# Norm scales, router and gates of a graph attention plus mixture-of-experts layer for four token tiles at once, attention loop written out

**Trace summary.** One profiled execution on the slowest core, in us unless ns is written; L12 is line 12 of the kernel. 1 busy time (PEld: TensorE's weight loads), 2 busy tenths in 40 slices (PEclk: granted clock), 3 DMA queues, 4 the chain that ended last, 5 costly groups with the idle time before them and its releaser, 6 DMA issues. The chain is left out here.

```text
span 1076.0 us, 25444 instructions
## 1 busy us (share of the span) xinstructions
PE 959.2 (89%) x7566; PEld 801.2 (74%) x7567; DVE 850.9 (79%) x1531; ACT 622.7 (58%) x970; POOL 803.4 (75%) x910
## 2 busy tenths in 40 slices
PE   5949998999898988989998973999999999999994
PEld 4848887888787877878887862777777777777763
DVE  6859999999999999999999844667675757576753
ACT  3668877787878877878777722333434343433341
POOL 2223798888888989888888843388888878888753
PEclk9988999999999999999999995999999999999998
DMA  8165777877677776867687257773332223232321
GB/s 255 13 223 186 231 236 204 265 215 237 198 242 212 227 222 221 253 193 240 206 263 230 69 205 234 266 203 55 44 54 44 54 44 54 41 57 36 45 42 20
DMA packets 92202, 170.47 MB, mean 158 GB/s; under 512 B 19952, under 2 KB 69360, under 8 KB 83824
## 3 DMA queue, kind: packets, MB, share of 16 engines
q1 hardware_dynamic: 57296, 133.00, 37.5%
q0 software_dynamic: 24048, 26.23, 15.1%
q10 hardware_dynamic: 10800, 10.52, 3.3%
HBM read 136.91 MB, written 41.19 MB: 166 GB/s over the span
## 5 line engine op out<-in xcount | busy, mean ns | idle before, releaser
L720 PE MATMUL acc<-wh,pt_hi 128*128 128x256 f16 x768 | 210.8, 274 | 47.2 <-DVE pt_lo L1138 47.2
L995 ACT ACTIVATE hf<-tp,b_cols 128x256 f32<-128x256 f32 (+1 forms) x312 | 116.2, 459 | 187.6 <-PE tp L803 183.5
L721 PE MATMUL acc<-wh,pt_hi 128*128 128x256 f16 x768 | 210.1, 274 | 0.0
L722 PE MATMUL acc<-wh,pt_lo 128*128 128x256 f16 x768 | 210.1, 274 | 0.0
L560 POOL DMA_INDIRECT rows_dram<-rows,slot x64 | 169.3, 2646 | 38.4 <-POOL rows L552 25.5
L636 POOL DMA_INDIRECT out<-y_sb,yidx x71 | 118.0, 1662 | 89.7 <-DVE y_sb L1386 41.6
L817 PE MATMUL acc<-w_sb,h_hi 128*128 x568 | 171.1, 380 | 5.1 <-issue 3.8
L801 PE MATMUL tp<-x_hi,w_sb 128*128 128x256 f16 (+1 forms) x624 | 162.2, 265 | 2.5 <-DVE x_lo L1358 2.4
L803 PE MATMUL tp<-x_down,w_sb 128*128 128x256 f16 (+1 forms) x624 | 162.2, 265 | 0.0
L802 PE MATMUL tp<-x_lo,w_sb 128*128 128x256 f16 (+1 forms) x624 | 161.8, 264 | 0.0
L1125 DVE SCALAR_TENSOR_TENSOR sc<-t_row,s_col 128x2048 f32<-128x2048 f32 x64 | 150.0, 2386 | 0.1
(11 more groups left out here) (171 smaller groups left out, 2041.8 us busy)
## 6 DMA issues: line engine op xcount, KB each, us to landing
adj_sb<-in_adj SPq DMA_DIRECT2D x64, 1024.0 KB, 6.9
x_late<-in_L_ffn_W SPq DMA_DIRECT2D x32, 512.0 KB, 10.0
wsplit_dram<-wsp SPq DMA_DIRECT2D x32, 512.0 KB, 9.2
w_sb<-wsplit_dram SPq DMA_DIRECT2D x32, 512.0 KB, 6.2
xs<-rows_dram ACTq DMA_DIRECT2D x32, 260.0 KB, 3.3
wsp<-in_L_ffn_W POOLq DMA_DIRECT2D x32, 256.0 KB, 3.7
x<-in_x SPq DMA_DIRECT2D x32, 128.0 KB, 9.5
out<-x SPq DMA_DIRECT2D x32, 128.0 KB, 9.1
```

The lines of the kernel that those rows point to most:

```text
L720: pe.matmul(o, pt_hi[g][:, cols], wh[:, j, 0, :], start=(j == 0), stop=False)
L721: pe.matmul(o, pt_hi[g][:, cols], wh[:, j, 1, :], start=False, stop=False)
L722: m = pe.matmul(o, pt_lo[g][:, cols], wh[:, j, 0, :], start=False, stop=False)
```

**Timings so far.**

| what | value |
|---|---|
| median of 3 runs | 1078.62 us (1078.36 to 1080.64) |
| the profiled execution: own time, span | 1077.54 us, 1076.0 us |
| granted TensorE clock, mean | 0.975 |
| TensorE matmul busy | 959.2 us, 89% of the span |
| VectorE busy | 850.9 us, 79% |
| GpSimd busy | 803.4 us, 75% |
| ScalarE busy | 622.7 us, 58% |

**Computes.**

```python
Wh = layernorm(x) @ W
e = leaky_relu((Wh @ a[:256])[:, None] + (Wh @ a[256:])[None, :], 0.2)
alpha = softmax(where((adj > 0) | eye(4096), e, -9e15), axis=1)
x = x + alpha @ Wh
xt = layernorm(x)
top_p, top_idx = top_k(softmax(xt @ Wr + br), 2)
weights = top_p / top_p.sum(-1)
xn = layernorm(xt)
y_e = gelu((xn * ln_g[e] + ln_b[e]) @ W1[e] + b1[e]) @ W2[e] + b2[e]
out = x + sum over the two chosen e of weights_e * y_e
```

**Modification.** The work between the attention output and the scatter is done once for four tiles: scales, logits, top two, one-hot rows, ranks and gates have a further axis of four. The diagonal of the mask is cleared by VectorE instead of GpSimd. The loops over tiles are written out for every engine, and the increments of `s_apart` go with the register waits. The ring of `rows` has eight places, that of `x1` six. `max` and `max_index` remain one call for each tile; the bias of the logits is added in a second operation, and the product with a sum becomes a product and a reduction. The diff, cut:

```diff
-    RING = 4
+    RB = 4
+    NBATCH = T // RB
+    RING = 2 * RB
+    XRING = 6
...
@@ GpSimd
-            def diagonal(n, u):
...
+            def row_scales(b):
+                m = mv[b % 2]
+                r = rs[b % 2]
+                pool.wait_ge(s_mv1, RB * b + RB)
+                pool.tensor_scalar(va[:, 0:RB], m[:, :, 1], 1.0 + LN_EPS, LN_EPS * LN_EPS, ALU.mult, ALU.add).then_inc(s_ve, 1)
+                pool.tensor_scalar(va[:, RB:2 * RB], m[:, :, 1], 1.0, LN_EPS, ALU.mult, ALU.add).then_inc(s_ve, 1)
+                pool.wait_ge(s_ve, 2 * b + 2)
+                pool.tensor_tensor(r[:, :], va[:, :], half_neg[:, 0:2 * RB], ALU.pow).then_inc(s_r1, 1)
...
+            def scatter_rows(b, k):
+                pool.wait_ge(s_slot, b + 1)
+                pool.wait_ge(s_meta, 2 * b + 2)
+                pool.wait_ge(s_gt, 4 * b + 4)
...
+            def attend(i):
+                b, q = i // RB - 2, i % RB
+                if in_batch(b):
+                    if q == 0:
+                        gates(b)
+                    scatter_rows(b, q)
+                if q == 0 and in_batch(b + 1):
+                    row_scales(b + 1)
+                if i + 1 < T:
+                    w_rest((i + 1) // CHUNKS, (i + 1) % CHUNKS)
+                if i + 2 < T:
+                    cast_w((i + 2) // CHUNKS, (i + 2) % CHUNKS)
...
+            for i in range(T + RB):
+                attend(i)
+            gates(NBATCH - 1)
+            for k in range(RB):
+                scatter_rows(NBATCH - 1, k)
@@ TensorE
+            def router_pos(b):
+                pe.wait_ge(s_oh, b + 1)
+                for k in range(RB):
+                    o = rt_ps[:, 64 + k * E:64 + (k + 1) * E]
+                    pe.matmul(o, tri[:, :], oh[:, k, :], start=True, stop=(k == 0))
+                    for j in range(k):
+                        pe.matmul(o, ones[:, :], oh[:, j, :], start=False, stop=(j == k - 1))
...
-                if within(i, 2, T + 1):
-                    router_t(i - 2, (r + 2) % RING)
+                if in_batch(b) and q in (1, 2):
+                    router_t(b, q - 1)
                 if now:
                     av(i, u, 0)
-                if within(i, 2, T + 1):
-                    router_mm(i - 2)
+                if in_batch(b) and q in (1, 2):
+                    router_mm(b, q - 1)
+                if in_batch(b) and q == 3:
+                    router_pos(b)
...
@@ ScalarE
+            def attend(i):
+                u, b, q = i % 2, i // RB - 1, i % RB
...
-                if within(i, 1, T):
-                    normalise(i - 1, 1 - u, back, back_o)
-                if within(i, 2, T + 1):
-                    gate_exp(i - 2, u)
                 if now:
-                    w_scaled(i, r)
+                    w_scaled(i)
+                if in_batch(b) and q == 0:
+                    for k in range(RB):
+                        normalise(b, k)
@@ VectorE
+            def diagonal(n, u):
+                for h in range(2):
+                    dve.wait_ge(s_mk[h], n + 1)
+                diag = bias_sb[u][:, n * P:(n + 1) * P]
+                dve.tensor_tensor(diag, diag, off_diag[:, :], ALU.mult).then_inc(s_dg, 1)
...
+            def choose_rows(b):
...
+                dve.tensor_copy(slot[b % 2][:, :, :], slotf[:, :, :]).then_inc(s_slot, 1)
...
+                b, q = i // RB - 1, i % RB
+                here = in_batch(b)
                 if behind:
                     row_sum(i - 1, v)
+                if ahead:
+                    diagonal(i + 1, v)
                 if behind:
                     row_reciprocal(i - 1)
...
+                if here and q == 2:
+                    logits(b)
                 if behind:
                     moments1(i - 1)
+                if here and q == 2:
+                    largest(b)
                 if now:
                     p_lo(i, 2)
+                if here and q == 2:
+                    experts(b)
                 if i + 2 < T:
                     scores(i + 2, u, 0)
+                if here and q == 2:
+                    keep_top(b)
+                    one_hots(b)
+                if here and q == 3:
+                    choose_rows(b)
+                if i + 2 < T:
                     scores(i + 2, u, 1)
```

More of the change, by code:

```diff
@@ L90, in build @@
         rt_ps = ctx.enter_context(nc.psum_tensor("rt_ps", [P, 512], F32))
-        x1 = [sb(f"x1_{r}", [P, D], F32) for r in range(RING)]
+        x1 = [sb(f"x1_{r}", [P, D], F32) for r in range(XRING)]
         ident = sb("ident", [P, P], F32)
@@ L119, in build @@
         wsp = [sb(f"wsp{q}", [P, 2 * CW], F16, front) for q in range(CHUNKS)]
-        xn = [sb(f"xn{u}", [P, D], F32, front) for u in range(2)]
-        xnt = [sb(f"xnt{u}", [P, D], F32, front) for u in range(2)]
-        rows = [sb(f"rows{r}", [P, ROW], F32, front) for r in range(RING)]
+        xnt_b = sb("xnt_b", [P, 2 * D], F32, front)
+        xnt = [row_like(xnt_b, u * D, D) for u in range(2)]
+        rows = sb("rows", [P, RING, ROW], F32, front)
+        xn = [rows[:, u, 0:D] for u in range(2)]
         w_r_sb = sb("w_r_sb", [P, KD, E], F32, front)
@@ L132, in build @@
         rinv = sb("rinv", [P, 2], F32, front)
[L133 to L137, removed]
+        mv = [sb(f"mv{u}", [P, RB, 2], F32, front) for u in range(2)]
+        va = sb("va", [P, 2 * RB], F32, front)
+        rs = [sb(f"rs{u}", [P, 2 * RB], F32, front) for u in range(2)]
+        nb = [sb(f"nb{u}", [P, RB], F32, front) for u in range(2)]
+        mr = sb("mr", [P, RB], F32, front)
+        gs = sb("gs", [P, RB], F32, front)
+        g2 = [sb(f"g2_{u}", [P, RB], F32, front) for u in range(2)]
         bs1 = sb("bs1", [P, 6], F32, front)
         dest = sb("dest", [P, T], F32, front)
[L140 to L143, removed]
+        gap_l = sb("gap_l", [P, RB], F32, front)
+        exp_gap = sb("exp_gap", [P, RB], F32, front)
+        both = sb("both", [P, RB], F32, front)
+        first = sb("first", [P, RB], F32, front)
         tri = sb("tri", [P, P], BF16, front)
@@ L146, in build @@
         off_diag = sb("off_diag", [P, P], BF16, front)
[L147 to L157, removed]
+        lg = sb("lg", [P, RB, E], F32, front)
+        top8 = sb("top8", [P, RB, 8], F32, front)
+        idx8 = sb("idx8", [P, RB, 8], U32, front)
+        idxf = sb("idxf", [P, RB, 2], F32, front)
+        oh1 = sb("oh1", [P, RB, E], F32, front)
+        oh2 = sb("oh2", [P, RB, E], F32, front)
+        oh = sb("oh", [P, RB, E], BF16, front)
+        posb = sb("posb", [P, RB, E], F32, front)
+        junk = [sb(f"junk{k}", [P, RB, E], F32, front) for k in range(2)]
+        slotf = sb("slotf", [P, RB, 2], F32, front)
+        slot = [sb(f"slot{u}", [P, RB, 2], U32, front) for u in range(2)]
         x_early = row_like(sc[0], 0, N).rearrange("p (t d) -> p t d", d=D)
@@ L253, in build @@
         s_sc = [sem(f"rows_scattered{r}") for r in range(RING)]
-        s_xr = [sem(f"x_tile_loaded{r}") for r in range(RING)]
+        s_xr = [sem(f"x_tile_loaded{r}") for r in range(XRING)]
         s_wf = [sem(f"w_chunk_loaded{q}") for q in range(CHUNKS)]
@@ L333, in chunks, with in_batch @@
                 chunk(c, c * TC)
[L335 to L343, removed]
+        def in_batch(b):
+            return 0 <= b < NBATCH
         def x_tile(i):
@@ L382, in _, with store_x1, load_x1, tile_step @@
             sp.dma_start(b_r_rep[:, :], b_r.rearrange("(o e) -> o e", o=1).broadcast_to([P, E])).then_inc(s_par2, 16)
-            def store_x1(n, r):
+            def store_x1(n):
                 sp.wait_ge(s_x1, X1 * n + 3)
[L387 to L402, removed]
-                    for h in range(2):
[L404 to L410, removed]
+                sp.dma_start(out_view[:, n, :], x1[n % XRING][:, :]).then_inc(s_out, 16)
+            def load_x1(n):
+                if n >= XRING:
+                    sp.wait_ge(s_row, n - XRING + 1)
+                    sp.wait_ge(s_out, 16 * (n - XRING + 2))
+                sp.dma_start(x1[n % XRING][:, :], x_view[:, n, :]).then_inc(s_xr[n % XRING], 16)
+            def tile_step(i):
+                e, q = i // CHUNKS, i % CHUNKS
+                if i >= CHUNKS:
+                    store_x1(i - CHUNKS)
+                if i + 1 < T:
+                    for h in range(2):
+                        sp.wait_ge(s_mk[h], i + 1)
+                        load_adj(i + 1, h)
+                if e > 0:
+                    store_w(e - 1, q)
+                load_w(e, q)
+                load_x1(i)
             sp.wait_ge(s_pc, 8)
@@ L415, in _ @@
             sp.wait_ge(s_xnt_ps, T)
[L416 to L420, removed]
+            for i in range(T):
+                tile_step(i)
+                if i == CHUNKS:
+                    sp.dma_start(b2_rep[:, :], b2.rearrange("(o e) d -> o (e d)", o=1).broadcast_to([P, E * D])).then_inc(s_b2, 16)
             for q in range(CHUNKS):
@@ L437, in _ @@
                 load_chunk(CHUNKS + q)
-            for n in range(T - RING, T):
```

(240 more changed lines are left out.)

124 lines of the change are left out of this document (21 added, 103 removed).

**Outcome.** New time over old: 0.9761, so faster.

The kernel after takes 1052.93 us, the median of 4 runs (1050.93 to 1057.45), against 1079.17 us before: 26.2 us less. The ratio is 0.9761, with a 95% interval of 0.9728 to 0.9795. The profiled execution took 1057.45 us, the longest of the four, beside 1077.54 us for the one before; its span is 1055.6 us against 1076.0 us, 20.4 us less.

What follows compares the result with a forecast made beforehand. The prediction took VectorE to bound the attention tiles, with TensorE next. From 1078.6 us it took off 37 us for the tiles and added 5 us for the end, giving 1046 us, range 1028 to 1066.

Steps and rivals of the forecast that it cites:

- VectorE bounds the tiles: In the 32 attention tiles, 17.53 us apart: VectorE sets the pace, 17.1 us a tile, falling to about 15.2.
- The cast of slots would give back 1.1 us a tile: VectorE's cast, 1.58 us a tile, done once for four tiles costs at most 0.5, so about 1.1 us goes.
- TensorE at 15.9 us a tile is the next limit: In the attention tiles: VectorE falls to about 15.2 us a tile, below the about 15.9 us TensorE needs.
- ScalarE's wait for the row shift: In the attention tiles: ScalarE's wait for GpSimd, 2.4 us a tile, comes only in one tile of four.
- four normalisations in a row: On ScalarE, one tile in four: 0.60 us each, ahead of the next pt_hi copy; 0.4 us a tile added.
- The end would cost 5 us: After the last batch's slots: eight scatters, about 10 us, mostly beside the table's building, and a longer chain; 5 us added.
- The chain from the last addition to the slots: At the router's end: the chain through four tiles is longer by 3 us.
- The written-out loops might wait for instructions: Tile loop, strongest way to slower: with diagonal held by GpSimd's subtraction, 1.8 us a tile, 1090 us; chance of slower 0.07.
- the tile term: Attention tiles: about 16.3 us a tile, 1.2 us less on 31 tiles, 37 us less.

**Why the prediction was right in time and wrong in what bounds the tiles.**

The main cause of the gain is that GpSimd no longer paces the attention tiles. Before, its list of waits names no other engine, and some 7 of its 17.5 us a tile it spent shut out by VectorE's large operations (an estimate from one tile: 4.79 us for an indirect store of 0.96, 2.85 for a power of 0.72, 1.59 for a row shift of 0.26). ScalarE waited for GpSimd's row shift, and VectorE for ScalarE's next copy of the transposed weights (pt_hi). With GpSimd's work put back on scratch and everything else as changed, the kernel took 1078.13 us, against 1079.92 before and 1052.93 with the whole change: of the 29.4 us that the attention tiles gain, 18.9 were lost again. The 10.5 us that stayed come with VectorE's batched work, the written-out loops and the larger rings together; the end of the router, 9.3 us longer after the change, takes nearly all of them. With GpSimd's row scales cut to one tile in four and nothing else, the kernel before came down to 1063.04 us, and its tiles took 16.4 us less.

Point by point:

- "VectorE bounds the tiles", read from its 195.02 us of 200 and compared with TensorE and ScalarE, not with GpSimd. This step failed. In that figure a wait counts as work: VectorE's cast of slots, 1.58 us in the mean for two columns against 0.17 alone, was held by GpSimd's weight subtraction, and a product of one-hot rows that takes 0.16 us alone took 0.72 in the mean. Without these two holds VectorE's work is some 172 of the 200 us or 15 us a tile (an estimate from these means), less than TensorE's 15.9. With only the loops written out VectorE was busy for 183.38 us, and the tile stayed at 17.5 us.
- The cast of slots would give back 1.1 us a tile. The size held for the cast: 184 ns, once for four tiles. But where it was given back without the batches, the tile was no shorter: in the kernel before with its loops written out, in a tile where the cast took 0.17 us, VectorE waited 2.92 us for pt_hi instead, and the tile took 17.92 us. And after the change the shut-outs moved to others: the masked minimum took 5.7 to 6.4 us instead of 4.42 in four of the tiles, and the addition of the router's bias 1.72 us in the mean of three.
- TensorE at 15.9 us a tile is the next limit. This fits, though no run tested it: after, TensorE is busy for 190.43 of 200 us, and VectorE waits 18.4 us of those 200 for pt_hi.
- ScalarE's wait for the row shift, 2.4 us a tile, was taken as no part of the 17.5 us, and its four normalisations in a row as 0.4 us a tile more. In the tile of the kernel before that was read the wait, 3.00 us, was on the path to the next masked minimum. The mechanism of the four in a row is there, with 5.11 us of waiting on VectorE in one tile, part of it made up in the next (18.84, then 14.22 us). The tiles came to 16.50 us in the profile, against 16.3 forecast.
- The end would cost 5 us. It cost 9.3 us, so this term was too small. The chain from the last addition to the slots grew by 6.4 us, not 3 (the power of eight columns takes 1.67 us against 0.72, then four normalisations of 2.07 us together, and two rounds of transposing and multiplying, one behind the other). From the slots to the load of the rows it is 2.7 us more (14.5 against 11.8), as the eight scatters and their landing outlast the table.
- The written-out loops might wait for instructions, and the time end at 1090 us. That did not come: written out alone, the kernel before took 1075.27 us, 4.6 us less. The sum was also off: 1.8 us on 31 tiles is 56 us, which makes 1102 us of the forecast's 1046, not 1090.

The measured time lies 6.9 us above the forecast of 1046 us: 32.6 us less were forecast, 26.2 came. That the tile term was near is luck: the same edit relieved GpSimd too, which the forecast had not counted as a bound. Had the change batched VectorE's work alone, the same reasoning would have forecast almost the same gain, and 1.8 us is what came with GpSimd's work put back.

What stays open: the kernel with GpSimd's work put back has GpSimd's operations in about the old number, but not the old waits between engines (ScalarE waits 13.5 us of 200 for the batch's shift, against 7.4 after), and its mean granted clock is lower, 0.956 against 0.968 after. So GpSimd's part is known only to some us. How much VectorE's batching and the larger rings give by themselves was not tried.

**What to carry to other kernels.**

An engine's busy share is not its work: look for small operations with a large mean time, see what runs on GpSimd or VectorE at that moment, and read the list of waits of each engine. An engine that waits for nobody may be the one that paces, but more than one can look so; taking work off it, or putting work back, decides. When work is taken from a pair of engines that shut each other out, cost both, and count what batching adds behind the last tile, where every step of the chain stands alone.

**What the runs showed of the hardware that was not expected.**

- An indirect store issued by GpSimd took 4.79 us under VectorE's masked minimum, and the next one 0.96 us after it. The first ended 0.99 us after VectorE's operation, as if the whole issue was put off, not slowed. GpSimd's power on two columns, 0.72 us alone, took 2.85 us under VectorE's scores.
- It also goes the other way: in the kernel after, a weight subtraction on GpSimd that had started first (260.02, 2.14 us) stretched the masked minimum from 4.42 to 6.10 us:

```profile
260.35 6.10 DVE L1125 CUSTOM_DVE_ANT_0 sc<-sc,bias_sb 128x4096 f32<-128x4096 f32 x1
```

```profile
260.02 2.14 POOL L509 TENSOR_TENSOR x_late<-x_late,wsp 128x1024 f32<-128x1024 f32 x1
```

  The 1.68 us added are about what was left of the subtraction (262.16 - 260.35 = 1.81).
- A saving of 0.5 us a tile on the pacing engine (the clearing of the mask's diagonal moved to VectorE) brought 2.5 us in all: the operations behind it were then held by VectorE's scores (1.93 and 2.36 us, against 1.59 and 0.33).
- In the kernel before with its loops written out, VectorE's busy time fell by 11.6 us of 200 and the tile got no shorter (17.55 us): its waits for ScalarE's pt_hi rose from 2.7 to 15.9 us.
